# Three program blocks made into one, and dummy matrix products kept only ahead of the attention

### What does this kernel compute?

```python
xn = _layernorm(x)
x = x + mamba2_0(xn) + ffn_0(xn)   # ffn_0: h = xn + attention(rmsnorm(xn)); h + moe(rmsnorm(h))
xn = _layernorm(x)
x = x + mamba2_1(xn) + moe_1(xn)   # moe_0: 8 experts of 1024, top 2;  moe_1: 16 experts of 176, top 6

def mamba2(x):
    gate, hBC, dt = split(x @ in_proj)
    h, B, C = split(silu(conv4(hBC) + conv_b))
    dt = softplus(dt + dt_bias)
    y = scan(exp(-exp(A_log) * dt), dt * h, B, C) + D * h
    return gated_rmsnorm(y, silu(gate)) @ out_proj
```

### What does the change do?

The three blocks become one: each stage returns one function per engine, and the engines run them in turn. The semaphores of the first stage are cleared by GpSimd alone once the experts have done 12 units, and those of the second layer are made from them; a semaphore `fresh` tells the other engines. Tiles of the second layer whose loads are issued early lie above the first 86016 bytes of a partition. Small chains of VectorE share one semaphore. The value of `longest` is read by each engine near the start of the experts. ScalarE takes the gathered tokens before any SiLU, and the rest of the convolutions and SiLUs moves between the first expert steps. Loads for the second layer are issued by SyncE after those of the first layer's experts. Of the `keep_warm` calls the three ahead of the attention stay. Cut to its core (indentation left out):

```diff
-def attention_block(nc, new, io, banks, k, experts, later):
+def attention_part(nc, sb, sem, io, banks, k, experts, later):
...
             pe.wait_ge(h_made, 1)
-            keep_warm(nc, banks[:, 7], k["ones"], 8)
             pe.wait_ge(norm_h.rooted, 1)
-            keep_warm(nc, banks[:, 7], k["ones"], 3)
             pe.wait_ge(t_made, 1)
...
             pe.wait_ge(slots.placed, 1)
-            keep_warm(nc, banks[:, 7], k["ones"], 4)
...
-            pe.wait_ge(mixer.gate_took, 2)
...
             mixer.act_take(act, 5)
-            for j in range(3):
-                mixer.act_silu(act, j)
-            for n in range(KH):
-                experts.act_gathered(act, 0, n)
             for j in range(0, NE0, 2):
                 mixer.act_gates(act, j)
-            for j in range(3, 6):
-                mixer.act_silu(act, j)
...
-            mixer.dve_convolve(dve, 1)
-            mixer.dve_convolve(dve, *mixer.turns[2])
-            mixer.dve_products(dve)
-            mixer.dve_convolve(dve, *mixer.turns[3])
...
-def experts0_block(nc, new, io, banks, k, experts, later):
+def experts0_part(nc, sb, sem, io, banks, k, experts, later, at_end):
...
+    def read_longest(eng):
+        eng.wait_ge(slots.counted, 1)
+        longest[eng] = eng.value_load(k["longest"][0:1], min_val=0, max_val=T)
...
+    def gpsimd_program(pool):
+        pool.wait_ge(experts.d_made, 12)
+        pool.wait_ge(experts.relued, 12)
+        pool.wait_ge(experts.g_made, 12)
...
+    def sync_program(sp):
+        read_longest(sp)
             experts.sp(sp, 0, range(experts.RAW, experts.NS))
-            with sp.If(sp.value_load(k["longest"][0:1], min_val=0, max_val=T) > CAP):
+        at_end["early"](sp)
+        with sp.If(longest[sp] > CAP):
...
+    def tensor_program(pe):
+        read_longest(pe)
             for s in range(experts.STEPS):
+            if s == 2:
+                pe.wait_ge(mixer_in.gate_took, 2)
                 experts.pe_step(pe, 0, s)
...
+            if s == NU - 4:
+                pe.wait_ge(k["fresh"], 1)
...
-            keep_warm(nc, banks[:, 2], k["ones"], 12)
-            with pe.If(pe.value_load(k["longest"][0:1], min_val=0, max_val=T) > CAP):
+        with pe.If(longest[pe] > CAP):
...
+    def scalar_program(act):
+        for n in range(2 * KH):
                         experts.act_gathered(act, 0, n)
+        for s in range(experts.STEPS):
                 experts.act_step(act, 0, s)
+            if s == 0:
+                mixer_in.act_silu(act, 0)
+            if s == 1:
+                mixer_in.act_silu(act, 1)
+                read_longest(act)
+            if s == 2:
+                for j in range(2, 4):
+                    mixer_in.act_silu(act, j)
+            if s == 3:
+                for j in range(4, 6):
+                    mixer_in.act_silu(act, j)
...
+        mixer_in.dve_convolve(dve, 1)
             for s in range(experts.STEPS):
                 experts.dve_step(dve, 0, s)
+            if s == 0:
+                mixer_in.dve_convolve(dve, *mixer_in.turns[2])
+            if s == 1:
+                mixer_in.dve_convolve(dve, *mixer_in.turns[3])
+                mixer_in.dve_products(dve)
+                read_longest(dve)
...
+        at_end["dve"](dve)
             mixer.dve_sum(dve)
             take_sum(dve, 0)
-            with dve.If(dve.value_load(k["longest"][0:1], min_val=0, max_val=T) > CAP):
+        dve.wait_ge(summed, 1)
+        with dve.If(longest[dve] > CAP):
...
-def layer1_block(nc, new, io, banks, k, out, stored):
+def layer1_part(nc, sb, sem, io, banks, k, out, stored):
...
+    def early_loads(sp):
+        sp.dma_start(scan.delta[:], io["delta1"]).then_inc(scan.delta_loaded, 16)
+        end.sp(sp)
+        experts.sp(sp, range(experts.AHEAD, experts.NS))
+    def early_dve(dve):
+        mixer.dve_setup(dve)
...
-            keep_warm(nc, banks[:, 2], k["ones"], 6)
-            pe.wait_ge(norm.taken, TT)
-            keep_warm(nc, banks[:, 2], k["ones"], 6)
+        pe.wait_ge(norm.counted, TT)
             pe.wait_ge(norm.rooted, 1)
-            keep_warm(nc, banks[:, 2], k["ones"], 3)
             pe.wait_ge(xn_made, 1)
...
+        @block.gpsimd
+        def _(pool):
+            attention["gpsimd"](pool)
+            moe["gpsimd"](pool)
+            nc.clear_and_free_semaphores(used_first)
+            nc.gpsimd.memset(mark[:], 0.0).then_inc(fresh, 1)
+            layer1.update(layer1_part(nc, sb1, semaphores("l1", kept)[0], io, banks, k, out, stored))
...
+        @block.tensor
+        def _(pe):
+            attention["tensor"](pe)
+            moe["tensor"](pe)
+            layer1["tensor"](pe)
...
+    nc.clear_and_free_semaphores(kept)
+    nc.all_engine_barrier()
```

More of the change, by code:

```diff
@@ L111, in __init__ @@
         self.power = self.mv[:, :, 1] if centred else self.ms[:]
-        self.chain, self.taken, self.counted, self.made, self.rooted = (
-            Chain(sem(name + "_chain")), sem(name + "_taken"), sem(name + "_counted"), sem(name + "_made"), sem(name + "_rooted"))
+        self.chain, self.counted, self.rooted = chain, sem(name + "_counted"), sem(name + "_rooted")
+        if not centred:
+            self.made = sem(name + "_made")
     def dve_1(self, dve):
         nc = self.nc
+        taken = [self.chain.link(nc.vector.bn_stats(self.stats[:, t], self.src[:, t])) for t in range(TT)]
         for t in range(TT):
-            nc.vector.bn_stats(self.stats[:, t], self.src[:, t]).then_inc(self.taken, 1)
-        for t in range(TT):
-            dve.wait_ge(self.taken, t + 1)
+            dve.wait_ge(self.chain.sem, taken[t])
             nc.vector.bn_aggr(self.mv[:, t], self.stats[:, t]).then_inc(self.counted, 1)
@@ L149, in __init__ @@
         self.gt, self.eq = (sb(name + s, [P, self.tt, X_, X_]) for s in ("_gt", "_eq"))
[L150 to L152 removed]
+        self.logits, self.shifted, self.exped, self.weighed = (sem(f"{name}_{s}") for s in ("logits", "shifted", "exped", "weighed"))
+        self.chain = chain
     def pe(self, pe):
@@ L205, with __init__ @@
 class Slots:
-    def __init__(self, nc, sb, sem, ps, router, flag, before, ones, numbers, place, onehot, longest):
+    def __init__(self, nc, sb, sem, chain, ps, router, flag, before, ones, numbers, place, onehot, longest):
         self.nc, self.ps, self.router, self.flag, self.before, self.ones, self.numbers, self.place, self.onehot, self.longest = (
@@ new lines, in attention_part @@
+    ident, eps = k["ident"], k["eps"][:, 0:1]
+    x_res, t_hi, t_lo = (k[s] for s in ("x_res", "t_hi", "t_lo"))
+    xn, hn, h_tok, t_tok = (sb(s, [P, TT, H]) for s in ("xn", "hn", "h_tok", "t_tok"))
+    hn_t, xn_t, t_t = (sb(s, [P, KH, T]) for s in ("hn_t", "xn_t", "t_t"))
+    k_t, v_tok = k["kv"][:, 0:KT * T].rearrange("p (m t) -> p m t", m=KT), k["kv"][:, KT * T:].rearrange("p (t n) -> p t n", t=TT)
+    ident_bf, mask_bf = sb("ident_bf", [P, P], BF16), sb("mask_bf", [P, T + P], BF16)
+    RW = KH * NKV * D
@@ new lines, in attention_part @@
+    wq = lambda u: chunk("wq_tiles", u // UNITS, KH * P)[:, u % UNITS]
+    wo = lambda u: chunk("wo_tiles", u // UNITS, H)[:, u % UNITS]
+    dram_of = lambda name, g: (io[name].rearrange("(k p) n -> p k n", p=P) if name in ("wk", "wv") else
+                               io[name][g * UNITS:(g + 1) * UNITS].rearrange("u p n -> p u n"))
+    ld = [sem(f"ld{i}") for i in range(NW)]
+    (ld_x, ld_small, ld_in0, constants, xn_made, hn_made, x_turned, hn_turned, xn_taken, hn_taken,
+     k_made, k_took, v_made, v_took, h_made, t_made, t_turned, t_taken, t_his, t_los, added, spread) = (sem(s) for s in (
+        "ld_x", "ld_small", "ld_in0", "constants", "xn_made", "hn_made", "x_turned", "hn_turned", "xn_taken", "hn_taken",
+        "k_made", "k_took", "v_made", "v_took", "h_made", "t_made", "t_turned", "t_taken",
+        "t_his", "t_los", "added", "spread"))
@@ new lines, in attention_part @@
+    first_eps, eps_set = sb("first_eps", [P, 1]), sem("eps_set")
+    chain = k["chain"]
+    norm_x = Norm(nc, sb, sem, chain, "nx", x_res, first_eps[:, 0:1], True)
+    norm_h = Norm(nc, sb, sem, chain, "nh", h_tok, eps, False)
+    ms2, std2, rstd2 = (sb(s, [P, TT]) for s in ("ms2", "std2", "rstd2"))
+    ms2_made, rooted2 = sem("ms2_made"), sem("rooted2")
+    a = Attention(nc, sb, sem, chain, banks, hn_t, wq, wo, k_t, v_tok, ident, ident_bf[:], mask_bf[:])
+    router = Router(nc, sb, sem, chain, "r0", banks[:, 1], t_t, slice(0, T), k["gw0"], k["lower0"], k["w_router"], X0, TOP0, True)
@@ new lines, in attention_part @@
+    slots = Slots(nc, sb, sem, chain, banks[:, 2], router, k["flag"], k["before"], k["ones"], k["slots"], k["place"], k["onehot"], k["longest"])
+    conv_outs, gate_s, dt, cp, dt_tile, DT, tiles = k["mixer0"]
+    mixer = MixerIn(nc, sb, sem, "m0", banks, [(bank, half * T) for bank in (0, 3, 5, 4, 6) for half in range(2)], (in_raw,), (xn_t,), k["conv0_w"], k["conv0_b"], k["dt0"], (1.0, 1.0),
```

(276 more changed lines are left out.)

988 lines of the change are left out of this document (358 added, 630 removed).

### What did one profiled run look like?

The page is one execution under the profiler, slowest core; times in us unless marked ns, Lnnn a source line. Parts: engine busy times, 40 slices in busy tenths (PEclk is TensorE's granted clock), DMA queues, the critical chain, the costliest instruction groups (busy, mean ns, idle before and its releaser), DMA issues. The chain is left out here.

```text
span 312.5 us, 5531 instructions; the slowest of 8 cores (311.0 to 312.5 us)
## 1 busy us (share of the span) xinstructions
PE 279.1 (89%) x2098; PEld 177.4 (57%) x2098; DVE 135.6 (43%) x365; ACT 132.5 (42%) x359; POOL 3.4 (1%) x14
## 2 busy tenths in 40 slices
PE   8898999999979970999999999999737897999993
PEld 8755767767757860354343354344527674647683
DVE  1325555654643796122611831331304488870231
ACT  1546566567555845322233231121400876532240
POOL 0000000000000000000000000000002000000000
PEclk9999999999999997799999999999895999999999
DMA  6999998000000031126898995957795641000000
GB/s 157 289 309 298 342 338 299 4 0 3 0 0 3 0 110 69 67 101 222 284 282 274 316 302 157 331 195 263 219 329 164 210 104 37 1 1 2 2 0 17
DMA packets 13654, 47.68 MB, mean 153 GB/s; under 512 B 1320, under 2 KB 6712, under 8 KB 12344
## 3 DMA queue, kind: packets, MB, share of 16 engines
q1 hardware_dynamic: 13192, 45.99, 45.8%
q10 hardware_dynamic: 432, 1.29, 1.6%
HBM read 47.11 MB, written 0.17 MB: 151 GB/s over the span
## 5 line engine op out<-in xcount | busy, mean ns | idle before, releaser
L1030 PE MATMUL banks<-t_raw,t_kv 128*32 128x512 f32 x384 | 47.6, 615 | 8.2 <-PEq L2142 8.2
L1121 DVE TENSOR_TENSOR t_x_g<-t_x_r,banks 128x256 f32<-128x256 f32 x24 | 10.1, 420 | 59.8 <-ACT t_x_r L1096 59.8
L1096 ACT ACTIVATE t_x_r<-banks 128x256 f32<-128x256 f32 x24 | 9.2, 384 | 58.8 <-PE banks L1030 58.8
L87 PE MATMUL banks<-t_ones 128*128 128x128 f32 x136 | 21.9, 332 | 9.5 <-PEq L2142 7.5
L1030 PEld LDWEIGHTS banks<-t_raw,t_kv 128*32 128x32 f32 x384 | 11.3, 111 | 28.5 <-issue 26.6
L87 PEld LDWEIGHTS banks<-t_ones 128*128 128x128 f32 x136 | 21.0, 245 | 10.1 <-issue 7.6
L561 ACT ACTIVATE t_probs<-banks,t_nb 128x256 f32<-128x256 f32 (+1 forms) x64 | 26.0, 425 | 0.0
L1056 PE MATMUL banks<-t_raw,t_x_g_t 128*32 128x256 f32 x384 | 25.5, 385 | 0.0
L495 PE MATMUL banks<-t_hn_t,t_weights 128*128 128x256 f32 x64 | 16.6, 381 | 1.2 <-DVE t_pt_b L598 1.2
L503 PE MATMUL banks<-t_weights,t_o 128*128 128x256 f32 x64 | 16.6, 381 | 0.0
L575 ACT ACTIVATE t_o<-banks 128x256 f32<-128x256 f32 x16 | 6.2, 385 | 24.4 <-PE banks L547 24.4
(11 more groups left out here) (308 smaller groups left out, 493.2 us busy)
## 6 DMA issues: line engine op xcount, KB each, us to landing
t_raw<-in_x_w SPq DMA_DIRECT2D x32, 768.0 KB, 8.4
t_raw<-in_x_w SPq DMA_DIRECT2D x7, 1088.0 KB, 7.2
t_weights<-in_wq_tiles SPq DMA_DIRECT2D x4, 512.0 KB, 12.3
t_weights<-in_wo_tiles SPq DMA_DIRECT2D x4, 512.0 KB, 11.2
t_in_raw<-in_in_w SPq DMA_DIRECT2D x1, 1344.0 KB, 7.0
t_in_raw<-in_in_w SPq DMA_DIRECT2D x1, 1160.0 KB, 12.6
t_x_raw<-in_x_w SPq DMA_DIRECT2D x1, 1088.0 KB, 11.5
t_s_delta<-in_delta SPq DMA_DIRECT2D x1, 1024.0 KB, 6.8
```

The lines of the kernel that those rows point to most:

```text
L87: nc.tensor.matmul(bank[:, 0:P], ones, ones, start=True, stop=True)
L1030: mm = self.nc.tensor.matmul(self.ps_uv[u % 2][rows, :], self.buf["x"][:, c, first:first + Q1], self.raw(s)[:, c * 2 * FS0:(c + 1) * 2 * FS0],
L1096: self.nc.scalar.activation(self.buf["r"][:, u % 2], self.ps_uv[u % 2][:, 0:FS0], ACT.Relu).then_inc(self.relued, 1)
L1121: self.nc.vector.tensor_tensor(self.buf["g"][:, u % 2], self.buf["r"][:, u % 2], self.ps_uv[u % 2][:, FS0:2 * FS0], ALU.mult).then_inc(sel ...
```

### How long did it take before?

| | |
|---|---|
| median of 3 runs | 314.81 us |
| the profiled execution | 314.67 us, span of its slowest core 312.5 us |
| TensorE busy | 279.1 us (89%) |
| VectorE busy | 135.6 us (43%) |
| ScalarE busy | 132.5 us (42%) |
| dummy products (L87) | 136, of 21.9 us |
| moved from and to HBM | 47.68 MB, mean 153 GB/s |

### What was predicted before the run?

Between stages the kernel was taken to wait for fences, not arithmetic. Terms: 8 + 1.7 - 1.5 + 2 + 5 - 4 - 3 = 8.2 us, plus about 2 for setup and clears, together 10 us: 304.5 us, range 297 to 312.

### Did it help?

New time over old: 0.9547, so faster.

The changed kernel takes 300.86 us (median) against 315.05 us: a ratio of 0.9547, 95% interval 0.9523 to 0.9571, so 4.5% faster. The prediction was 304.5 us, with a range of 297 to 312. One of the four runs of each kernel fell in a slow state of the chip, at 341.88 and 338.72 us, and the ratio leaves these two out. The profiled execution took 300.94 us, the span of its slowest core is 299.2 us (312.5 before).

A forecast was written before the change was run, and what follows sets the result against it.

The forecast's parts named there:

- the experts waited at their start for work that they did not need: Between gather and first expert product: TensorE's 8.17 us wait goes as the product follows the gather, about 8 us less.
- the slow first step: First 16 expert products after the gap: 3.64 us, 1.92 later; up to 1.7 us less if the clock stays up.
- the convolutions between the expert steps: In the first expert steps: moved convolutions delay the gates and give back an estimated 1.5 us.
- the price of the missing dummies in front of the router: Before the router: TensorE idle, then transposes and 8 products at half clock; 4 us charged.
- half of the second border: Between experts' sum and second layer: of VectorE's 10.4 idle us, barrier and clears go, the jump stays; 5 us less.
- Dummies that still ran when the normalized rows were there: After the experts' sum: rows ready at 240.2 us, dummies hold TensorE until 242.1; the last 2 us go.
- Clock at the start of the second layer: Start of the second layer: without dummies TensorE runs at half clock; 3 us charged.
- Early setup and the clears at the end: Removing the early setup and one more set of semaphore clears at the end: about 2 us less.
- the first border: Between attention's end and the experts: the forecast had 4.2 us gained there.

### Why was the prediction right in direction and too small in size?

**Right: the experts waited at their start for work that they did not need.** The forecast took 8 us for TensorE's wait between the gather of the tokens and the first expert product, and up to 1.7 us for the slow first step behind it. The wait fell from 8.17 us to none, and the first step of 16 products from 3.64 to 1.92 us. With one block but the old order of convolutions and SiLUs the kernel took 306.4 us, 5.6 us more than the change, so of the 10.0 us gained between the spreading of the slots and the product with the router's weights more than half is the order; the rest, 4.4 us in the trace, is that no engine has to finish everything before the experts may begin.

**Too dear: the convolutions between the expert steps.** They were charged 1.5 us for delaying the experts' gates. They cost nothing: from the second expert step to the product with the router's weights it is 5.88 us before and 5.89 us after. In the kernel before VectorE stood idle for about 2 us between two gates of the experts, and there a convolution fits.

**Right in size: the price of the missing dummies in front of the router.** It was put at 4 us for transposes and 8 products at half the clock behind 3.5 us of idle TensorE. Doubling the two (0.66 and 1.89 us) gives only 2.6 us, so the rest of the charge stood on no row. In the traces the slots are spread 3.8 us later behind the transposes: 2.8 us up to the router's first result and 0.9 us because a second group of 8 products, 3.65 us where it was 1.97, stands in front of the counting of the slots. The granted clock from the transposes to the gather was 1.00 before and 0.58 after on the mean, between the two levels of 2.4 and 1.2 GHz. With those dummies alone put back the changed kernel took 296.98 us, 3.9 us less than without. That idleness lowers this clock and activity raises it again is also what the Trainium skill says, "TensorE: Matmul & The Clock Gate", section "What's actually happening"; the trace agrees, 1.89 us becoming 3.62 for the same 8 products.

**The step that failed: half of the second border.** The forecast saw 10.4 us of idle VectorE between the experts' sum and the second layer. It named the meeting of the engines, the clearing of semaphores and the jump over the expert turns that only run when an expert has over 96 tokens, and counted on half, 5 us, because "every engine still jumps". Of the 10.6 us from the sum to the statistics of the second layer's norm 9.9 went. The jump is indeed the larger part: with the skipped turns cut out of the kernel before it took 308.1 us and not 315.7, and between TensorE's last dummy product and the second layer 1.4 us were left, on every core. But its price is not one price for all engines in series. In the old kernel TensorE began its jump only when its dummies were done (228.95 us, with the sum ended at 226.01), all others waited for it at the meeting, and the second layer began at 236.4 us. How much the dummies put off is less sure: with the later dummies taken out of the kernel before, TensorE could begin its jump 3.7 us earlier against the sum, but only 2.1 us came back and the jump took longer; why stays open. In one block each engine jumps when its own work is over, and VectorE, whose skipped part is shorter, lost only 0.63 us (that the length is why was not tried). ScalarE and TensorE still stand idle for 5.7 and 6.4 us, but most of that runs beside the sum and the statistics. What shows is 1.6 us in front of the norm's square root and 1.0 us in front of the transposes of its rows, and with the turns cut out of the changed kernel it took 297.33 us, 3.5 us less. The Trainium skill, "Runtime: NRT & Kernel Launch", section "Instruction fetch mechanics", says that a taken branch to beyond what is already fetched has to wait for a fetch; the trace agrees, with three packets on the instruction queues at this border of the slowest core and none where the turns are cut out.

**Smaller terms.** Dummies that still ran when the normalized rows were there: 2 us forecast, 1.8 us in the trace of before; 1.0 us of it was lost again to TensorE's jump. Clock at the start of the second layer: 3 us charged, 2.0 us measured (0.5 in the transposes and their copy, 1.5 in the first projections, where 12 products take 4.91 and not 2.97 us). Early setup and the clears at the end: 2 us forecast; 1.1 us from the statistics of the norm, which no longer stand behind a setup of 1.86 us, and at most 0.4 us at the end (time less span was 2.17 us, and is 1.74).

**The sum.** In the traces it is 6.1 us at the first border (10.0 gained, 3.9 lost by the clock) and 8.3 us at the second, 14.4 together; 1.2 us of it is missing in the spans of the two profiled cores, 1.0 of them ahead of both borders, and the medians differ by 14.2. The forecast had 4.2 and 6. The main cause of the outcome is that no engine waits any more for the slowest engine's way to a block's end: for the convolutions and SiLUs in front of the experts (10.0 us less between the spreading of the slots and the product with the router's weights), and for TensorE's jump behind them (9.9 us less between the sum and the statistics). The other half of the change, taking dummies out, did not help: without its later dummies the old kernel took 317.0 us against 315.7.

### What carries over to other kernels?

A meeting of all engines cost 1.4 us here by itself, and beyond that what its slowest engine still had to do, so ask of each engine what stands between its last useful instruction and the meeting: here a jump over unused code, put off by dummy products, and convolutions that nothing needed yet. An idle stretch with several suspects in it should not be split by half: cut one suspect out, as the two kernels without the skipped turns did. Dummy products pay where TensorE's next work is on the path and the gap in front of it is idle (3.9 us ahead of the router), and cost where they stand in front of something that is not arithmetic (about 2 us came back at the end of the experts when they were taken out).

### What was not expected of the hardware?

Around the jump over skipped code TensorE stood idle for 6.4 us and ScalarE for 5.7 us in the changed kernel (5.5 to 6.5 and 5.0 to 5.9 us over the eight cores), and VectorE, with less to skip, for 0.63 us on every core. With the code cut out these were 3.37 and 3.57 us, which ended with the data that the engines waited for, and none. The jump does not show as busy time, and in the kernel before the chain of waits, followed back from the end, stops at 236.4 us without naming it. GpSimd's fill of 128x2048 values takes 1.81 us; where it ran beside VectorE's small setup operation at the start of the second layer, that took 1.86 us, and 0.15 us where the fill came 46 us earlier.
